# The first context chunk's statistics and the inverse scales moved from SyncE's queue to ScalarE's, and that chunk normed one q piece later

**Profiler page.** The page is one execution under the profiler, slowest core; times in us unless marked ns, Lnnn a source line. Parts: engine busy times, 40 slices in busy tenths (PEclk is TensorE's granted clock), DMA queues, the critical chain, the costliest instruction groups (busy, mean ns, idle before and its releaser), DMA issues. The chain is left out here.

```text
span 1476.7 us, 22445 instructions
## 1 busy us (share of the span) xinstructions
PE 1444.3 (98%) x7938; PEld 872.4 (59%) x7938; DVE 1268.0 (86%) x1112; ACT 705.0 (48%) x821; POOL 101.8 (7%) x66
## 2 busy tenths in 40 slices
PE   8988999999999999999999999999999999999997
PEld 7866888888887444444444444444444444444774
DVE  6746878778774999999999999999999999996987
ACT  4422222222232665665656556565565656654342
POOL 0400000000000000000000000000000000001775
PEclk9998999999999999999999999999999999999998
DMA  8786777677667445541551551551452452403552
GB/s 278 262 240 234 258 261 225 223 249 239 242 196 248 113 102 185 137 109 44 136 127 26 135 128 32 133 127 38 122 128 47 111 128 56 103 16 94 156 165 86
DMA packets 156992, 219.22 MB, mean 148 GB/s; under 512 B 39697, under 2 KB 89873, under 8 KB 149777
## 3 DMA queue, kind: packets, MB, share of 16 engines
q1 hardware_dynamic: 153792, 213.35, 49.4%
q10 hardware_dynamic: 3152, 5.25, 1.0%
HBM read 133.70 MB, written 84.84 MB: 148 GB/s over the span
## 5 line engine op out<-in xcount | busy, mean ns | idle before, releaser
L1158 ACT ACTIVATE prob<-score_ps 128x1024 f32<-128x1024 f32 x512 | 483.0, 1032 | 198.7 <-PE score_ps L1105 198.7
L1117 PE MATMUL value_ps<-prob,v_st 128*64 128x512 f32 x2048 | 467.7, 598 | 1.0 <-DVE prob L1200 1.0
L1216 DVE TENSOR_TENSOR prob_sum<-prob_sum,prob 128x2048 f32<-128x2048 f32 x192 | 440.1, 2292 | 13.5
L1105 PE MATMUL score_ps<-q_st,k_st 64*128 64x512 f32 x3072 | 394.5, 402 | 2.2 <-PEq L112 2.1
L1105 PEld LDWEIGHTS score_ps<-q_st,k_st 64*128 64x128 f32 x3072 | 271.3, 184 | 173.7 <-issue 105.6
L1200 DVE TENSOR_SCALAR prob<-prob 128x4096 f32<-128x4096 f32 x128 | 292.6, 2286 | 41.3 <-ACT prob L1158 39.1
L1117 PEld LDWEIGHTS value_ps<-prob,v_st 128*64 128x64 f32 x2048 | 135.6, 136 | 267.6 <-issue 265.4
L873 DVE TENSOR_TENSOR k_cos<-k_raw,rope 128x1024 f32<-128x1024 f32 x32 | 39.2, 1224 | 64.3 <-ACT k_raw L702 64.3
L1525 POOL MEMSET unround<- 128x1 f32 x1 | 0.1, 98 | 1281.7 <-POOLq L122 1281.7
L702 ACT ACTIVATE k_raw<-proj_ps 128x1024 f32<-128x1024 f32 x31 | 31.9, 1029 | 111.9 <-PE proj_ps L245 111.9
L711 ACT ACTIVATE v_out<-proj_ps 128x1024 f32<-128x1024 f32 x31 | 31.9, 1030 | 110.5 <-PE proj_ps L245 110.5
(11 more groups left out here) (125 smaller groups left out, 1320.3 us busy)
## 6 DMA issues: line engine op xcount, KB each, us to landing
k_st<-k_scr SPq DMA_DIRECT2D x128, 256.0 KB, 6.2
k_scr<-k_hi SPq DMA_DIRECT2D x64, 256.0 KB, 2.9
v_scr<-v_out SPq DMA_DIRECT2D x32, 512.0 KB, 3.8
k_scr<-k_lo SPq DMA_DIRECT2D x64, 256.0 KB, 4.4
q_st<-q_scr SPq DMA_DIRECT2D x16, 1024.0 KB, 10.6
v_st<-v_scr SPq DMA_DIRECT2D x16, 1024.0 KB, 13.5
q_scr<-q_hi SPq DMA_DIRECT2D x32, 256.0 KB, 5.2
q_scr<-q_lo SPq DMA_DIRECT2D x32, 256.0 KB, 4.7
```

The source lines that it names most:

```text
L1105: last = pe.matmul(score_ps[:, u % BANKS, a, :], k_st[slot][rows, k_part, s * P:(s + 1) * P], q_st[slot][rows, q_part, cols], start=(t == ...
L1117: last = pe.matmul(value_ps[rows, :], v_st[slot][:, s, rows], prob[:, b % 2, i, a * CH:(a + 1) * CH], start=(s == 0), stop=(s == STEPS - 1))
L1158: act.activation(prob[:, b % 2, u % BATCH_UNITS, :], score_ps[:, u % BANKS, :, :], ACT.Exp, scale=SCALE).then_inc(exped, 1)
L1216: dve.tensor_tensor(total, total, halves[j], ALU.add).then_inc(added, 1)
```

**Old kernel.**

| what | value |
|---|---|
| median of three runs | 1479.47 us (1477.96 to 1479.47) |
| the profiled execution, its own time | 1478.47 us |
| its span | 1476.7 us |
| TensorE busy | 1444.3 us (98%) |
| VectorE busy | 1268.0 us (86%) |
| ScalarE busy | 705.0 us (48%) |
| TensorE busy from 105.00 to 112.80 us | 0.00 of 7.80 us |
| TensorE busy from 118.00 to 125.00 us | 3.09 of 7.00 us |
| TensorE busy from 132.20 to 172.00 us | 39.80 of 39.80 us |
| granted clock from 112.80 to 118.00 us | 0.50 of full |
| TensorE waiting for q_lo, whole span | 12.6 us, 2 times, longest 8.7 us |

**Reference program.**

```python
lat = layer_norm(layernorm(x), g_lat, b_lat)         # 2 x 1024 rows of 512
ctx = layer_norm(ctx_1024, g_ctx, b_ctx)             # 2 x 2048 rows of 512
q = lat @ Wq                                         # 512 -> 1024
k, v = split(ctx @ Wkv, 2)                           # 512 -> 2048
k = rope(k, cos, sin)
attn = softmax(clip(q @ k.T / 8, -11, 11)) @ v       # 16 heads of 64
x = x + tanh(g_xattn) * (attn @ Wo + bo)
rhs_scale = max(abs(rhs), axis=0) / 127
q_rhs = clip(round(rhs / rhs_scale), -127, 127)      # 8-bit weight
x = x + tanh(g_ffn) * (int_matmul(quantised layernorm(x), q_rhs) * scales)
```

**Change tried.** The store of the first chunk's statistics and the loads that spread them leave SyncE's queue for ScalarE's, and so do the store of the scales and the load of the inverse row. On ScalarE each of them stands behind a copy of a q piece: the scales' store behind (n, m) = (2, 4), the inverses' load behind (2, 5), the statistics' store behind (2, 7), the spreading loads behind (3, 0). For n = 3, `normalise_columns` moves from m = 1 to m = 2, `affine_columns` from 3 to 4, `tok_split` from 3 to 5, and `wo_low` from 6 to 7. Chunks 1 to 7 are handled as before.

```diff
@@ SyncE: spread_stats (still used for chunks 1 to 7)
             sp.wait_ge(stat_stored, 16 * (c + 1))
-            if isinstance(c, int) and c == 0:
-                sp.wait_ge(tok_lo_made, QCH)
@@ SyncE: the loop over q pieces (store_scales and load_inverses leave this engine)
-                if (n, m) == (2, 7):
-                    spread_stats(0, 0, 0)
-                if (n, m) == (2, 4):
-                    store_scales()
-                if (n, m) == (2, 6):
-                    load_inverses()
@@ ScalarE: new functions
+        def store_scales():
+            act.wait_ge(rhs_inv_made, 1)
+            act.dma_start(ready.scale_scr.rearrange("f (p t) -> p f t", t=KT), rhs_scales[:, :, :]
+                          ).then_inc(ready.scale_stored, 16)
+
+        def load_inverses():
+            act.wait_ge(ready.scale_stored, 16)
+            act.dma_start(inv_row[:, :], ready.scale_scr[1:2, :].broadcast_to((P, DIM))).then_inc(inv_row_in, 16)
+
+        def store_first_stats():
+            act.wait_ge(ctx_rstd_made, 1)
+            act.dma_start(stat_scr[0:2, :].rearrange("f (p t) -> p f t", t=CT), stat[:, 0, :, :]).then_inc(stat_stored, 16)
+
+        def spread_first_stats():
+            act.wait_ge(stat_stored, 16)
+            act.wait_ge(tok_lo_made, QCH)
+            for f in range(2):
+                act.dma_start(rows[:, 0, f, :], stat_scr[f:f + 1, :].broadcast_to((P, CH))).then_inc(rows_in[0], 16)
@@ ScalarE: the loop over q pieces
-                if m == 3 and n + 1 == QCH:
+                if (n, m) == (2, 4):
+                    store_scales()
+                if (n, m) == (2, 5):
+                    load_inverses()
+                if (n, m) == (2, 7):
+                    store_first_stats()
+                if (n, m) == (3, 0):
+                    spread_first_stats()
+                if (n, m) == (3, 4):
                     affine_columns(0, 0)
-                if m == 5 and n + 1 == QCH:
+                if (n, m) == (3, 5):
                     wo_high(0)
@@ VectorE: the loop over q pieces
-                if n + 1 == QCH and m == 6:
+                if n + 1 == QCH and m == 7:
                     wo_low(0)
-                if n + 1 == QCH and m == 7:
                     rhs_integers(0)
-                if m == 1 and n + 1 == QCH:
+                if m == 2 and n + 1 == QCH:
                     normalise_columns(0, 0)
-                if m == (4 if n == 0 else 3):
+                if m == (4, 3, 3, 5)[n]:
                     tok_split(n + 1, slot, tok if n + 1 < QCH else ctok[0])
```

More of the change, by code:

```diff
@@ L463, in load_rhs_column @@
             sp.dma_start(rhs_col[:, :], rhs_t.rearrange("(p t) k -> p t k", t=KT)[:, i, :]).then_inc(rhs_col_in, 16)
[L465 to L472, removed]
         def load_piece(i, wo_row, rhs_row):
```

**Estimate beforehand.** TensorE was taken to bound the kernel, stalled by VectorE's late q_lo; K starting at about 116 us instead of 125.03 wins 9 to 10 us, which should reach the end: 1470 us, 8 times in 10 between 1464 and 1476.

**After the run.** Run time stayed within half a per cent, down by 0.3%.

| kernel | median us (lowest to highest) | ratio to before, 95% interval |
|---|---|---|
| before, beside it | 1478.74 (1476.48 to 1479.47) | |
| changed | 1474.27 (1471.35 to 1475.68) | 0.997 (0.9958 to 0.9981) |

Over seven runs of each, the kernel is 4.5 us faster, 0.3%. The first fence is TensorE's timeline of the changed kernel, in the columns of the earlier trace rows; the three lines are all its waits from 78 to 136 us.

What follows compares the result with a forecast made beforehand.

Steps and rivals of the forecast that it cites:

- TensorE stands still because VectorE sits in the norm: Before a q piece and the first K matmuls, TensorE waits 8.68 and 3.94 us for q_lo from VectorE, idle 12.35 us in normalise_columns.
- its 8.68 us wait before a q piece nearly vanishes: TensorE, last latents chunk: with the norm one piece later, q_lo of piece (3, 2) no longer waits for the rows.
- the statistics' store lands about 5.5 us after its issue from ScalarE's queue: First chunk's 4 KB store: issue at 91, 5.5 us to land against 8.2 before, spreading loads 4.5, rows at about 102.
- K follows the norm by about 14 us: From norm at 102 to first K matmul at about 116, through norm, affine, q_hi and q_lo, split and two last q_lo.
- the wo piece is in place in time: ScalarE's queue: load issued after piece (3, 3), near 107.5, 5.0 us to landing, holding ScalarE till about 113; it fits.
- The way to the other side: In-order ScalarE sits out a 10 us store, q_hi of (3, 1) waits, rows no earlier: about 1482 us; chance of slower 0.05.
- the 9 to 10 us forecast for K: First K matmuls start at about 116 us instead of 125.03, winning 9 to 10 us; the second stall stays.

**Why the prediction came out as it did.**

The main cause: the K matmuls start 5.16 us earlier (119.87 us instead of 125.03), because both things that held them back were moved. The norm, one piece later, no longer stands in front of the low part of q piece (3, 2). And the wo piece, a weight whose high part ScalarE makes ahead of its last two q copies, is in place in time: ScalarE stood 6.8 us for it in the kernel before and 1.8 us after. Its load went out at 117.94 us before and at 112.32 after, and it landed after 4.2 us.

Neither part of the change does this alone: with only the places of the norm, the affine, the split and the wo piece's low part moved, the kernel took 1477.15 us, and with only the four transfers moved to ScalarE's queue 1478.2, against 1478.62. The later places alone brought the wo piece's load to 112.45 us, but there it took 9.7 us. The queue's share was not faster statistics but a SyncE queue that did not have to sit out their store: the next 1 MB row load went out at 92.96 us instead of 102.70 with the places alone, and so was out of the way of the wo piece's load. Two runs show this. With the row load put back near the wo piece's (issued at 104.16 us) and the statistics left on ScalarE's queue, the wo piece took 9.1 us again and K started at 122.51, 2.64 us later, of which 0.95 was left at the end of the profiled execution (the kernel took 1474.81 us). With all transfers on SyncE's queue, the later places, and ScalarE's work on the wo piece moved behind the last q copy, the kernel took 1473.0 us against 1477.89, 4.9 us won, with K at 119.60 us: once the wo piece holds nothing up, the other queue is not needed for the gain. The scales' store was not moved by itself in any run.

Point by point:

- That TensorE stands still because VectorE sits in the norm, and that this is where the gain lies: right. That its 8.68 us wait before a q piece nearly vanishes: half right. The wait before piece (3, 6) is gone, but 3.87 us stand before (3, 7) and 0.92 before (3, 5); with the 2.51 before K, 12.6 us in two waits became 7.3 in three.
- That the statistics' store lands about 5.5 us after its issue from ScalarE's queue, and the rows are there at about 102: this is the term that was mis-sized. The store took 10.2 us and the norm, which waits for the rows, began at 106.67, 4.7 us late, about the size of the miss (1474.27 us against 1470). The issue came 1.4 us earlier than assumed (89.57 against 91), and the spreading loads took 5.6 us instead of 4.5. The reasoning was that the scales' store "has the same size and landed in 4.4 us", "so much of the 8.2 is what lies ahead in SyncE's queue". But the scales' store met engines that were empty or about to run dry: in the kernel before, where it was issued at 86.94 us, they show no packet from 86 to 87 us and 9 from 89 to 90, and in the changed kernel 33 from 84 to 86, behind its issue at 81.39. The statistics' store was issued among a 1 MB load and the q stores. With the inverse row's load taken off ScalarE's queue, so that nothing stood ahead of the store there, it still took 9.9 us, and the kernel 1474.53 us. In five profiled kernels that store it from ScalarE's queue, with the load of the next rows beside it or after it and with or without the inverse row ahead, it took 8.7 to 10.2 us; in three that store it from SyncE's queue 8.2 to 8.4. A change of queue did not take it out of the traffic. The Trainium skill says in "DMA: Bandwidth & Descriptors", section "Issuing engines are not separate DMA queues", that transfers issued from different engines run on the same 16 DMA engines and interleave. The trace agrees: from 93 to 98 us the store's 272 packets moved while SyncE's queue showed 101.1% of the 16 engines' time.
- That K follows the norm by about 14 us (102 to 116): right; 13.2 us were measured, in the changed kernel and again in the run with the row load and the wo piece's high part both moved later, whose norm began at 104.36 us.
- That the wo piece is in place in time: true of the changed kernel, and in part luck. The prediction took its load at the 5.0 us of the kernel before and did not ask what moves ahead of it; with the later places alone it took 9.7. Nor did it see that in the kernel before it was the wo piece that set K, or that the freed queue is what makes it fit. With the row load moved behind the store, the norm began 2.64 us earlier and K 2.64 us later, because ScalarE waited 8.31 us for the wo piece.
- The way to the other side, in which ScalarE sits out a store of 10 us and holds q_hi of (3, 1): its premise came true, 10.2 us, and the copies of (3, 1) to (3, 4) all came from 100.96 us on. It cost TensorE one wait of 0.92 us and not the gain, because TensorE had four PSUM banks of q pieces in hand and the rows still came 0.89 us earlier than before.

The range, 1464 to 1476 us, held the time, in its upper half; it was wide enough for a store nearly twice as long as assumed. Of the 9 to 10 us forecast for K, 5.16 came.

How much of the store's 10.2 us is which traffic stays open, and so does why none of its packets is recorded in the first 3 us. Full engines at the moment of issue are not enough: the scales' store of the changed kernel was issued with SyncE's queue at 106.9% of the engines' time (81 to 82 us) and landed after 4.8 us. Taking the next row load away left it at 8.7 us; a run with the 1 MB column load or the q stores out of its way was not made.

**What to carry to other kernels.**

When a wait is to be shortened, list what stands next in order on each engine between it and the work you want earlier, with the wait of each: here the next one, a weight piece that nobody needed yet, took back two thirds of the gain when only the places were changed, and moving it behind the urgent copies won as much as the change of queue did. An in-order queue that sat out a round trip through DRAM cost less here by its own transfer than by the bulk loads that it held back and then sent all at once, ahead of a small urgent one. Do not price a small transfer by the same one at a quiet time: look at what the DMA engines carry in the microseconds after its issue.

**What the runs showed of the hardware.**

A 4 KB store took 4.4 to 5.2 us in every one of the eight profiled executions when it carried the scales, and 8.2 to 10.2 us when it carried the first statistics 6.5 to 8.2 us later. In the changed kernel the same statistics of chunks 1 to 7 landed after 2.8 to 5.2 us. With the store alone in its queue (issued at 89.60 us) no packet of it was recorded before 93 us. In the changed kernel its 272 packets were over by 98 us, and it landed at 99.8: none of its queue's packets is in the records from 98 to 100 us. The Trainium skill ("DMA: Bandwidth & Descriptors", section "Queues, rings and completion order") has a DMA's semaphore increment land only after all earlier writes of that DMA engine, of any queue. No run here shows that this made the gap at the end: it is as long where the engines are nearly empty. The scales' store of the changed kernel had its packets over by 84 us and landed at 86.2, with 33 packets of all queues from 84 to 86; and in the kernel before the second chunk's statistics landed at 146.6 us, with no packet at all from 145 to 147. So the first statistics' extra time lies before and among their packets, not behind them: in the changed kernel the first packet came 3.4 us after the issue and the packets took about 5 us, against about 1.2 us each for the scales.

The granted clock fell after waits of a few microseconds. Four matmuls took 2.08 us after a wait of 3.87 us, 1.07 us in full flow and 1.19 us after a wait of 0.92 us; the granted clock was 0.50 of full from 111.9 to 116 us, the lower of the two levels, 1.2 of 2.4 GHz. Before the change they also took 2.08 us, after a wait of 8.68 us: the matmuls behind the wait of 3.87 us ran as slowly as those behind one more than twice as long. The length of the wait does not fix it by itself: in the run with all transfers on SyncE's queue and the wo piece's high part last, the first four behind a wait of 4.13 us took 1.57 us and the next four 1.91.
